# A recurrence of 3128 steps: output gates in two halves, the scan's second wait moved, 28 moving columns, no fillers

## The chip, the cores and the metric

The kernel runs on one core of a Trainium2 chip, in one launch. The metric is the device time of one execution in microseconds, as the median of the runs shown. A profiled execution gives the trace from which the rows below are read. Engines are called TensorE (PE in the profile, PEld for its weight loads), VectorE (DVE), ScalarE (ACT), GpSimd (POOL) and SyncE (SP).

## What is computed

The input is x (3125 x 256) with 50,000 edges. Four blocks follow each other, each adding to x what it computes from its layer norm: a graph convolution in four layers, a recurrence over the 3125 nodes in their order, a graph attention layer, and a mixture of 8 experts. The recurrence is what the change touches:

```python
def step(carry, xs):
    h, c = carry
    xi_t, xf_t, xg_t, xo_t = xs
    i_t = jax.nn.sigmoid(xi_t + h @ V_i)
    f_t = jax.nn.sigmoid(xf_t + h @ V_f)
    g_t = jnp.tanh(xg_t + h @ V_c)
    o_t = jax.nn.sigmoid(xo_t + h @ V_o)
    c_new = h * c + i_t * g_t
    h_new = o_t * jnp.tanh(c_new)
    return ((h_new, c_new), h_new)
```

The batch is 1, and h and c have 256 values. The gate f isn't used by c_new, so the kernel computes three gates (i, g, o). No step can begin before the one ahead of it has given h.

## The kernel before, in words

The program is a row of phases, with a barrier between them: norm, edges, graph convolution (`gcn_phase`), the recurrence (`cell_phase`, `scan_phase`, `add_phase`), norm, `max_phase`, `gat_phase`, norm, `expert_phase`. All engines are programmed by hand, each with its own stream; waits are on semaphores (`wait_ge`), and their order in the code is the order on the engine. The profile's line numbers are those of the code.

`cell_phase` leaves the products of x with the input weights for all steps in SBUF, as `preT`. `scan_phase` (line 961) then runs 782 loops of four steps (`SLOTS` = 4, slot number `b`), 3128 in all. h lies as two columns of 128 values, H[:, b, 0] ("low") and H[:, b, 1] ("high"). Each gate has a low and a high half too, and sigmoid is computed as a tanh with scaled weights.

TensorE. Gates are accumulated in PSUM: bank pair LO holds the low halves of the i and g gates, HI the high halves, OG both halves of the output gate. Each pair has two sides, each good for `STEPS` = 2 steps. `seed(side)` (line 1056) first writes the input products of the next two steps into a side, by matmuls with the identity, 4 of 96 columns for each of the three banks, one for each 32-row quadrant. `add(bank, j, b, k)` (line 1065) then adds the product of V with half k of H: 2 gate halves x 4 quadrants = 8 matmuls of 128 x 32 weights. The moving operand is one column of H, repeated W = 24 times, so all W result columns are alike and only the first is used. The order in a step is: wait for H low; add LO and HI with k = 0; wait for H high; add LO with k = 1 (then `lo_ready`), HI with k = 1 (`hi_ready`), OG with k = 0 and 1 (`o_ready`). In odd slots the seeds follow (lines 1091 to 1095). Last come fillers, matmuls of 128 bf16 columns into a bank that nobody reads: 11 in even slots, 2 in odd ones (lines 1097 and 1098).

ScalarE, per step: tanh of LO (line 999), of HI (1001), of both output halves in one instruction (1003), then the tanh of the new c, low (1005) and high (1007).

VectorE, per step: two scans that make c low (1031) and c high (1034), H low (1037), H high (1039), and the product h x c for the next step (1043), which increments `w_ready`. The first scan waits both for that semaphore and for line 999. In even slots a copy of two steps' input products into `stage` follows (1046), and once per loop a copy of H into `hist` (1048).

GpSimd meanwhile clears the matrix `countT` and adds 392 indirect transfers to it, for the attention block; that ends about a fifth of the way through the recurrence.

Of the kernel before, what the change touches and what calls it, by code (L numbers as in the profile page):

```python
# [30 lines left out]
BANK = 512  # L31
# [7 lines left out]
STEPS = 2  # L39
# [921 lines left out]
def scan_phase(nc, io, dr, preT, hist):  # L961
# [2 lines left out]

    W, FW = 24, 128
    FILL = (11, 2)
    with Phase(nc, "sc") as ph:
        V = ph.sb("V", [P, 2, 768])  # L970
        AB, C = ph.sb("AB", [P, 2, 2, 2]), ph.sb("C", [P, 2, 2])
        O, Tc, H = ph.sb("O", [P, 2]), ph.sb("Tc", [P, 2]), ph.sb("H", [P, SLOTS, 2])
        warm = ph.sb("warm", [P, BANK], BF16)
        stage, staged = ph.sb("stage", [P, 2, 6, STEPS]), ph.sem("staged")
        ident, made = transposer(nc, ph)
        idxT, cnt, idx, val = ph.sb("idxT", [P, EB], U32), ph.sb("cnt", [P, EB]), ph.sb("idx", [P, EG], U32), ph.sb("val", [P, EG])
        zeros, zero_ready, zeroed = ph.sb("zeros", [P, N]), ph.sem("zero_ready"), ph.sem("zeroed")
        LO, HI, OG = ph.ps("LO", [P, 2, BANK]), ph.ps("HI", [P, 2, BANK]), ph.ps("OG", [P, 2, BANK])
        junk = ph.ps("junk", [P, BANK])
        V_in, V_ready, cleared, w_ready = (ph.sem(k) for k in ("V_in", "V_ready", "cleared", "w_ready"))  # L980
        lo_ready, hi_ready, o_ready = (ph.sem(k) for k in ("lo_ready", "hi_ready", "o_ready"))
        iga_ready, igb_ready, ca_ready, cb_ready, ta_ready, tb_ready, ha_ready, hb_ready = (
            ph.sem(k) for k in ("iga_ready", "igb_ready", "ca_ready", "cb_ready", "ta_ready", "tb_ready", "ha_ready", "hb_ready"))
        lists_in, scattered, added, copied = (ph.sem(k) for k in ("lists_in", "scattered", "added", "copied"))
        block = ph.block()
        banks = ((LO, 0), (HI, 2), (OG, 4))

        @block.sync
        def _(sp):
            sp.dma_start(V[:, :, :], io["V"].rearrange("(k p) n -> p k n", p=P)).then_inc(V_in, 16)  # L990

        @block.scalar
        def _(act):
            with act.Fori(0, LOOPS) as i:
                for b in range(SLOTS):
                    t = i * SLOTS + b + 1
                    now = slice(b % STEPS * W, 2 * STEPS * W, STEPS * W)
                    act.wait_ge(lo_ready, t)
                    nc.scalar.activation(AB[:, 0, :, 0], LO[:, b // STEPS, now], ACT.Tanh).then_inc(iga_ready, 1)  # L999
                    act.wait_ge(hi_ready, t)  # L1000
                    nc.scalar.activation(AB[:, 1, :, 0], HI[:, b // STEPS, now], ACT.Tanh).then_inc(igb_ready, 1)
                    act.wait_ge(o_ready, t)
                    nc.scalar.activation(O[:, :], OG[:, b // STEPS, now], ACT.Tanh)  # L1003
                    act.wait_ge(ca_ready, t)
                    nc.scalar.activation(Tc[:, 0:1], C[:, 0, 1:2], ACT.Tanh).then_inc(ta_ready, 1)  # L1005
                    act.wait_ge(cb_ready, t)
                    nc.scalar.activation(Tc[:, 1:2], C[:, 1, 1:2], ACT.Tanh).then_inc(tb_ready, 1)  # L1007

        @block.vector
        def _(dve):  # L1010
            nc.vector.memset(AB[:, :, :, :], 0.0)
            nc.vector.memset(warm[:, :], 0.0)
            nc.vector.memset(hist[:, T_PAD:N, :], 0.0)
            nc.vector.memset(H[:, :, :], 0.0).then_inc(cleared, 1)
            dve.wait_ge(cleared, 1)

            nc.vector.memset(AB[:, :, 1, 1], 0.5)
            dve.wait_ge(V_in, 16)
            Vg = V[:, :, :].rearrange("p k (q g u) -> p (k q) g u", q=4, g=3)
            nc.vector.tensor_scalar_mul(Vg[:, :, 0:3:2, :], Vg[:, :, 0:3:2, :], 0.25).then_inc(V_ready, 1)  # L1020
            nc.vector.tensor_scalar_mul(Vg[:, :, 1, :], Vg[:, :, 1, :], 0.5).then_inc(V_ready, 1)
            nc.vector.tensor_copy(stage[:, 0, :, :], preT[:, :, 0:STEPS]).then_inc(staged, 1)
            dve.sem_inc(ha_ready, 1)
            dve.sem_inc(hb_ready, 1)
            dve.sem_inc(w_ready, 1)
            with dve.Fori(0, LOOPS) as i:
                for b in range(SLOTS):
                    t = i * SLOTS + b + 1
                    dve.wait_ge(w_ready, t)
                    dve.wait_ge(iga_ready, t)  # L1030
                    nc.vector.tensor_tensor_scan(C[:, 0, :], AB[:, 0, 0, :], AB[:, 0, 1, :], 1.0, ALU.add, ALU.mult)\  # L1031
                        .then_inc(ca_ready, 1)
                    dve.wait_ge(igb_ready, t)
                    nc.vector.tensor_tensor_scan(C[:, 1, :], AB[:, 1, 0, :], AB[:, 1, 1, :], 1.0, ALU.add, ALU.mult)\
                        .then_inc(cb_ready, 1)
                    dve.wait_ge(ta_ready, t)
                    nc.vector.scalar_tensor_tensor(H[:, b, 0:1], O[:, 0:1], 1.0, Tc[:, 0:1], ALU.add, ALU.mult).then_inc(ha_ready, 1)  # L1037
                    dve.wait_ge(tb_ready, t)
                    nc.vector.scalar_tensor_tensor(H[:, b, 1:2], O[:, 1:2], 1.0, Tc[:, 1:2], ALU.add, ALU.mult).then_inc(hb_ready, 1)
                    dve.wait_ge(ha_ready, t + 1)  # L1040
                    dve.wait_ge(hb_ready, t + 1)

                    nc.vector.tensor_tensor(AB[:, :, 0, 1], H[:, b, :], C[:, :, 1], ALU.mult).then_inc(w_ready, 1)  # L1043
                    if b % STEPS == 0:

                        nc.vector.tensor_copy(stage[:, 1 - b // STEPS, :, :], preT[:, :, bass.ds(i * SLOTS + b + STEPS, STEPS)])\
                            .then_inc(staged, 1)
                nc.vector.tensor_copy(hist[:, bass.ds(i * SLOTS, SLOTS), :], H[:, :, :])

        @block.tensor  # L1050
        def _(pe):
            pe.wait_ge(made, 2)
            pe.wait_ge(cleared, 1)
            pe.wait_ge(V_ready, 2)

            def seed(side):

                for bank, j in banks:
                    for q in range(4):
                        nc.tensor.matmul(bank[32 * q:32 * q + 32, side, 0:2 * STEPS * W], ident[:, 32 * q:32 * q + 32],  # L1060
                                         stage[:, side, j:j + 2, :].rearrange("p j s -> p (j s)").unsqueeze(2)
                                         .to_broadcast([P, 2 * STEPS, W]), start=True, stop=False, tile_position=(0, 32 * q),
                                         skip_group_check=True)

            def add(bank, j, b, k):

                for g in range(2):
                    col = (g * STEPS + b % STEPS) * W
                    gate, half = PLACE[j + g]
                    for q in range(4):  # L1070
                        c = q * 192 + gate * 64 + half * 32
                        last = nc.tensor.matmul(bank[32 * q:32 * q + 32, b // STEPS, col:col + W],  # L1072
                                                V[:, k, c:c + 32], H[:, (b - 1) % SLOTS, k:k + 1].to_broadcast([P, W]),
                                                start=False, stop=(k == 1), tile_position=(0, 32 * q), skip_group_check=True)
                return last

            for _ in range(20):
                nc.tensor.matmul(junk[:, :], warm[:, 0:P], warm[:, :], start=True, stop=True)
            pe.wait_ge(staged, 1)
            seed(0)  # L1080
# [557 lines left out]
```

## Time and profile before

| | us |
|---|---|
| median of 2 runs | 8657.1 |
| lowest and highest run | 8654.77, 8659.44 |
| the profiled execution's own time | 8662.01 |
| its span, first to last instruction | 8660.4 |
| mean granted TensorE clock, share of full | 0.89 |

The span is what a sum over instructions is made against; what lies around it is 1.6 us. Busy shares are over the whole span and average phases with different limits. A matmul record holds the latency from issue to the written result, so records overlap, and the issue rate is read from the starts.

### The profile page before, as it was taken

What the parts mean: (1) busy time and instruction counts of PE and PEld (TensorE: products, weight loads), DVE (VectorE), ACT (ScalarE), POOL (GpSimd) and SP (SyncE); (2) the same over time, 40 slices, a digit from 0 to 9 for tenths busy, and PEclk for the clock granted to TensorE, in tenths of its full rate; (3) what the DMA queues carried; (4) which work ended last, traced back from release to release, by engine and by line L of the source; (5) the groups of instructions that cost most, each with busy time, mean ns of one, the idle gap of its engine ahead of it and who ended that gap; (6) DMA issues with size and microseconds to landing.
All of it is one profiled execution on the core that took longest, in us unless ns stands there. A gap on an engine that the chain in (4) does not pass through costs nothing. (4 is left out here: it accounts for less than half of the span.)

```text
span 8660.4 us, 807149 instructions
## 1 busy us (share of the span) xinstructions
PE 7119.6 (82%) x366104; PEld 5809.4 (67%) x366104; DVE 3790.7 (44%) x20691; ACT 3075.5 (36%) x17349; POOL 1450.0 (17%) x1003
## 2 busy tenths in 40 slices
PE   3333329988999999999999999999999997048588
PEld 1000004446888889999999999999999996037466
DVE  3444410014444444444444444444444444769622
ACT  1223311112333334444444444444444442348322
POOL 1666650000466640000000000000000001000100
PEclk7555559999999999999999999999999998579699
DMA  5111137753211110000000000000000001575310
GB/s 219 5 3 5 5 64 272 265 205 142 72 0 0 0 0 0 0 0 0 0 0 0 0 0 0 0 0 0 0 0 0 0 0 57 211 128 161 92 50 21
DMA packets 266369, 428.76 MB, mean 50 GB/s; under 512 B 157208, under 2 KB 217072, under 8 KB 243076
## 3 DMA queue, kind: packets, MB, share of 16 engines
q1 hardware_dynamic: 126372, 304.92, 11.3%
q0 software_dynamic: 126768, 75.13, 6.2%
q10 hardware_dynamic: 13184, 48.21, 1.4%
q8 instruction: 17, 0.28, 0.0%
q14 instruction: 28, 0.23, 0.0%
HBM read 320.58 MB, written 107.57 MB: 49 GB/s over the span
## 5 line engine op out<-in xcount | busy, mean ns | idle before, releaser
L1072 PE MATMUL sc_HI<-sc_H,sc_V 128*32 128x24 f32 x100096 | 1945.8, 190 | 12.9 <-issue 4.6
L1072 PE MATMUL sc_LO<-sc_H,sc_V 128*32 128x24 f32 x100096 | 1946.3, 194 | 9.2 <-DVE sc_H L1037 5.9
L1072 PEld LDWEIGHTS sc_LO<-sc_H,sc_V 128*32 128x32 f32 x100096 | 1532.6, 109 | 456.5 <-DVE sc_H L1037 269.6
L1098 PE MATMUL sc_junk<-sc_warm 128*32 128x128 bf16 x20332 | 1656.5, 220 | 0.0
L1072 PE MATMUL sc_OG<-sc_H,sc_V 128*32 128x24 f32 x100096 | 1578.3, 193 | 8.1 <-issue 3.6
L1072 PEld LDWEIGHTS sc_HI<-sc_H,sc_V 128*32 128x32 f32 x100096 | 1537.9, 110 | 40.2 <-issue 15.2
L999 ACT ACTIVATE sc_AB<-sc_LO 128x2 f32<-128x2 f32 x3128 | 538.2, 172 | 2696.6 <-PE sc_LO L1072 2694.2
L1072 PEld LDWEIGHTS sc_OG<-sc_H,sc_V 128*32 128x32 f32 x100096 | 1301.2, 108 | 16.5 <-issue 15.1
L1031 DVE TENSOR_TENSOR_SCAN sc_C<-sc_AB 128x2 f32<-128x2 f32 x3128 | 505.6, 162 | 1780.1 <-ACT sc_AB L999 1780.1
L1098 PEld LDWEIGHTS sc_junk<-sc_warm 128*32 128x32 bf16 x20332 | 1241.3, 96 | 0.0
L1037 DVE SCALAR_TENSOR_TENSOR sc_H<-sc_O,sc_Tc 128x1 f32<-128x1 f32 x3128 | 497.9, 159 | 702.5 <-ACT sc_Tc L1005 702.5
L190 POOL DMA_INDIRECT s_count<-ed_val,ed_idx x392 | 702.0, 1791 | 373.7 <-DMA s_count<-ed_val,ed_idx 175.2
L299 PE MATMUL ed_dot_a<-ed_code 24*128 24x512 bf16 x392 | 228.6, 583 | 602.6 <-DVE ed_code L243 515.9
L323 POOL MEMSET ad_ident<- 128x128 f32 x1 | 0.2, 204 | 4077.6 <-POOLq L81 4077.6
L1003 ACT ACTIVATE sc_O<-sc_OG 128x2 f32<-128x2 f32 x3128 | 538.2, 172 | 384.9 <-PE sc_OG L1072 12.1
L1120 POOL DMA_INDIRECT s_countT<-sc_val,sc_idx x392 | 609.5, 1555 | 299.4 <-DMA s_countT<-sc_val,sc_idx 175.6
L1043 DVE TENSOR_TENSOR sc_AB<-sc_H,sc_C 128x2 f32<-128x2 f32 x3128 | 510.6, 163 | 327.0
L299 PEld LDWEIGHTS ed_dot_a<-ed_code 24*128 24x128 bf16 x392 | 39.6, 101 | 895.4 <-issue 586.8
L1005 ACT ACTIVATE sc_Tc<-sc_C 128x1 f32<-128x1 f32 x3128 | 607.5, 194 | 0.0
L1007 ACT ACTIVATE sc_Tc<-sc_C 128x1 f32<-128x1 f32 x3128 | 603.0, 193 | 0.0
L1060 PE MATMUL sc_LO<-sc_stage,sc_ident 128*32 128x96 f32 x12520 | 586.4, 258 | 0.0
L451 PE MATMUL gc_acc<-gc_cnt,gc_hs_slot 128*128 128x512 f32 (+3 forms) x1400 | 557.2, 550 | 2.9 <-DMA gc_cnt<-s_count 2.9
(225 smaller groups left out, 9013.8 us busy)
## 6 DMA issues: line engine op xcount, KB each, us to landing
gc_cnt<-s_count SPq DMA_DIRECT2D x100, 1600.0 KB, 6.7
s_count<-n_zeros ACTq DMA_DIRECT2D x25, 1600.0 KB, 37.6
s_countT<-sc_zeros POOLq DMA_DIRECT2D x25, 1600.0 KB
mx_cnt<-s_count SPq DMA_DIRECT2D x25, 1600.0 KB, 6.7
ga_ct<-s_countT SPq DMA_DIRECT2D x125, 320.0 KB, 3.0
ga_wh<-s_wh SPq DMA_DIRECT2D x125, 128.0 KB, 2.8
n_x<-s_x SPq DMA_DIRECT2D x75, 128.0 KB, 2.1
ga_srow<-s_q SPq DMA_DIRECT2D x1, 6400.0 KB, 23.0
```

Source lines behind the costliest of these rows:

```text
L190: nc.gpsimd.indirect_dma_start(out=count[:, :], out_offset=bass.IndirectOffsetOnAxis(ap=idx[:, j:j + 1], axis=0), in_=val[:, j:j + 1], in_ ...
L451: last = nc.tensor.matmul(acc[0:F, c:c + w], hs_slot[:, u, 0:F], cnt[:, u, c:c + w], start=False, stop=False, skip_group_check=True)
L999: nc.scalar.activation(AB[:, 0, :, 0], LO[:, b // STEPS, now], ACT.Tanh).then_inc(iga_ready, 1)
L1003: nc.scalar.activation(O[:, :], OG[:, b // STEPS, now], ACT.Tanh)
L1005: nc.scalar.activation(Tc[:, 0:1], C[:, 0, 1:2], ACT.Tanh).then_inc(ta_ready, 1)
L1007: nc.scalar.activation(Tc[:, 1:2], C[:, 1, 1:2], ACT.Tanh).then_inc(tb_ready, 1)
L1031: nc.vector.tensor_tensor_scan(C[:, 0, :], AB[:, 0, 0, :], AB[:, 0, 1, :], 1.0, ALU.add, ALU.mult)\
L1043: nc.vector.tensor_tensor(AB[:, :, 0, 1], H[:, b, :], C[:, :, 1], ALU.mult).then_inc(w_ready, 1)
L1060: nc.tensor.matmul(bank[32 * q:32 * q + 32, side, 0:2 * STEPS * W], ident[:, 32 * q:32 * q + 32], stage[:, side, j:j + 2, :].rearrange("p ...
L1072: last = nc.tensor.matmul(bank[32 * q:32 * q + 32, b // STEPS, col:col + W], V[:, k, c:c + 32], H[:, (b - 1) % SLOTS, k:k + 1].to_broadcas ...
L1098: nc.tensor.matmul(junk[0:32, 0:FW], warm[:, 0:32], warm[:, 0:FW], start=True, stop=True)
L1120: nc.gpsimd.indirect_dma_start(out=dr["countT"][:, :], out_offset=bass.IndirectOffsetOnAxis(ap=idx[:, j:j + 1], axis=0), in_=val[:, j:j + ...
```

## The change

Five things are done in `scan_phase`; nothing else is touched.

1. The bank pair OG becomes two pairs, OA (output gate, low half) and OB (high half), each with its semaphore. TensorE adds OA with k = 0 and 1, then OB. ScalarE activates the low half ahead of the low tanh of c, and the high half between the two tanh. `seed` writes n x STEPS x W columns, for n = 2, 2, 1, 1 gate halves: 16 matmuls instead of 12.
2. `add` takes a list of gates. Of HI with k = 0, gate 0 stays ahead of the wait for H high and gate 1 goes behind LO with k = 1.
3. The first scan no longer waits for `w_ready`. VectorE waits for it right after line 1043, and the wait is held by an increment of a semaphore `passed`.
4. W goes from 24 to 28.
5. The fillers go, and so does their bank; the 20 matmuls ahead of the loop write to LO.

```diff
-    W, FW = 24, 128
-    FILL = (11, 2)
+    W, FW = 28, 128
+    FILL = (0, 0)
...
-        LO, HI, OG = ph.ps("LO", [P, 2, BANK]), ph.ps("HI", [P, 2, BANK]), ph.ps("OG", [P, 2, BANK])
-        junk = ph.ps("junk", [P, BANK])
+        LO, HI, OA, OB = (ph.ps(k, [P, 2, BANK]) for k in ("LO", "HI", "OA", "OB"))
...
-        banks = ((LO, 0), (HI, 2), (OG, 4))
+        banks = ((LO, 0, 2), (HI, 2, 2), (OA, 4, 1), (OB, 5, 1))
+        spare = BANK // 2
...
-                    act.wait_ge(o_ready, t)
-                    nc.scalar.activation(O[:, :], OG[:, b // STEPS, now], ACT.Tanh)
+                    o = b % STEPS * W
+                    act.wait_ge(oa_ready, t)
+                    nc.scalar.activation(O[:, 0:1], OA[:, b // STEPS, o:o + 1], ACT.Tanh)
                     act.wait_ge(ca_ready, t)
                     nc.scalar.activation(Tc[:, 0:1], C[:, 0, 1:2], ACT.Tanh).then_inc(ta_ready, 1)
+                    act.wait_ge(ob_ready, t)
+                    nc.scalar.activation(O[:, 1:2], OB[:, b // STEPS, o:o + 1], ACT.Tanh)
                     act.wait_ge(cb_ready, t)
...
-                    dve.wait_ge(w_ready, t)
                     dve.wait_ge(iga_ready, t)
...
                     nc.vector.tensor_tensor(AB[:, :, 0, 1], H[:, b, :], C[:, :, 1], ALU.mult).then_inc(w_ready, 1)
+                    dve.wait_ge(w_ready, t + 1)
+                    dve.sem_inc(passed, 1)
...
-                for bank, j in banks:
+                for bank, j, n in banks:
                     for q in range(4):
-                        nc.tensor.matmul(bank[32 * q:32 * q + 32, side, 0:2 * STEPS * W], ident[:, 32 * q:32 * q + 32],
+                        nc.tensor.matmul(bank[32 * q:32 * q + 32, side, 0:n * STEPS * W], ident[:, 32 * q:32 * q + 32],
...
-            def add(bank, j, b, k):
-
-                for g in range(2):
+            def add(bank, j, b, k, gates=(0, 1)):
+
+                for g in gates:
...
                     add(LO, 0, b, 0)
-                    add(HI, 2, b, 0)
+                    add(HI, 2, b, 0, (0,))
                     pe.wait_ge(hb_ready, t)
                     add(LO, 0, b, 1).then_inc(lo_ready, 1)
+                    add(HI, 2, b, 0, (1,))
                     add(HI, 2, b, 1).then_inc(hi_ready, 1)
-                    add(OG, 4, b, 0)
-                    add(OG, 4, b, 1).then_inc(o_ready, 1)
+                    add(OA, 4, b, 0, (0,))
+                    add(OA, 4, b, 1, (0,)).then_inc(oa_ready, 1)
+                    add(OB, 5, b, 0, (0,))
+                    add(OB, 5, b, 1, (0,)).then_inc(ob_ready, 1)
```

## Rows read from the trace of the kernel before

**Rows 1.** The page: span, and busy time and share of each engine
```profile
span 8660.4 us, 807149 instructions
PE 7119.6 (82%) x366104; PEld 5809.4 (67%) x366104; DVE 3790.7 (44%) x20691; ACT 3075.5 (36%) x17349; POOL 1450.0 (17%) x1003
```

**Rows 2.** Line 999, once per step: count, ns min/median/max, first and last start
```profile
L999 ACT ACTIVATE sc_AB<-sc_LO x2464: 172/172/173, 3200.8 to 7198.6; 128x2 f32<-128x2 f32 x190
...
L999 ACT ACTIVATE sc_AB<-sc_LO x514: 172/172/173, 2239.9 to 3182.6; 128x2 f32<-128x2 f32 x172
```

**Rows 3.** Timeline of ScalarE, slot 1: start us, us, line, tiles, [idle before]
```profile
4002.62 0.17 ACT L999 ACTIVATE sc_AB<-sc_LO 128x2 f32<-128x2 f32 x1 [0.82 <-PE sc_LO L1072]
4002.78 0.17 ACT L1001 ACTIVATE sc_AB<-sc_HI 128x2 f32<-128x2 f32 x1
4003.07 0.17 ACT L1003 ACTIVATE sc_O<-sc_OG 128x2 f32<-128x2 f32 x1
4003.14 0.19 ACT L1005 ACTIVATE sc_Tc<-sc_C 128x1 f32<-128x1 f32 x1
4003.23 0.19 ACT L1007 ACTIVATE sc_Tc<-sc_C 128x1 f32<-128x1 f32 x1
```

**Rows 4.** Timeline of VectorE: end of a loop, then slot 1
```profile
4000.47 0.16 DVE L1043 TENSOR_TENSOR sc_AB<-sc_H,sc_C 128x2 f32<-128x2 f32 x1
4000.61 0.17 DVE L1048 COPY hist<-sc_H 128x8 f32 x1
...
4002.89 0.16 DVE L1031 TENSOR_TENSOR_SCAN sc_C<-sc_AB 128x2 f32<-128x2 f32 x1 [0.51 <-ACT sc_AB L999]
4002.98 0.16 DVE L1034 TENSOR_TENSOR_SCAN sc_C<-sc_AB 128x2 f32<-128x2 f32 x1
4003.37 0.16 DVE L1037 SCALAR_TENSOR_TENSOR sc_H<-sc_O,sc_Tc 128x1 f32<-128x1 f32 x1 [0.22 <-ACT sc_Tc L1005]
4003.46 0.16 DVE L1039 SCALAR_TENSOR_TENSOR sc_H<-sc_O,sc_Tc 128x1 f32<-128x1 f32 x1
4003.72 0.16 DVE L1043 TENSOR_TENSOR sc_AB<-sc_H,sc_C 128x2 f32<-128x2 f32 x1
```

**Rows 5.** Timeline of TensorE, slot 1: first start, to last end, xrecords
```profile
4001.96 0.33 PE L1072 MATMUL sc_LO<-sc_H,sc_V 128*32 128x24 f32 x16
4002.10 0.30 PE L1072 MATMUL sc_HI<-sc_H,sc_V 128*32 128x24 f32 x16
4002.23 0.31 PE L1072 MATMUL sc_LO<-sc_H,sc_V 128*32 128x24 f32 x14
...
4002.53 0.47 PE L1072 MATMUL sc_OG<-sc_H,sc_V 128*32 128x24 f32 x30
4002.85 0.38 PE L1060 MATMUL sc_LO<-sc_stage,sc_ident 128*32 128x96 f32 x8
...
4003.20 0.35 PE L1060 MATMUL sc_OG<-sc_stage,sc_ident 128*32 128x96 f32 x8
...
4003.58 0.22 PE L1072 MATMUL sc_LO<-sc_H,sc_V 128*32 128x24 f32 x3
```

**Rows 6.** Timeline of the attention stage: VectorE ends, ScalarE starts
```profile
7801.10 1.67 DVE L1375 SCALAR_TENSOR_TENSOR ga_e<-ga_srow,ga_t,ga_e 128x640 f32<-128x640 f32 x2
...
7802.81 1.27 ACT L1358 ACTIVATE ga_e<-ga_e 128x1280 f32<-128x1280 f32 x1 [0.28 <-DVE ga_e L1375]
```

**Rows 7.** Line 1026, VectorE's loop, from 4000.89 to 4000.93: register work behind the branch
```profile
L1026 DVEq FUSED_REGOPS  x1: 63/63/63, 4000.9 to 4000.9; - x1
```

**Rows 8.** Line 1030, the scan's extra wait, from 3200 to 7200
```profile
L1030 DVEq EVENT_SEMAPHORE  x2464: 21/21/21, 3201.0 to 7198.8; - x190
```

**Rows 9.** Stretches: busy us of PE, PEld, DVE, ACT, POOL; clock, DMA share, GB/s
```profile
3200.00:7200.00 4000.00, 4000.00 (x282178) 3649.87 (x282178) 1882.06 (x14172) 1687.74 (x12320) 0.00 (x0) 1.00 0.00 0
7795.00:7855.00 60.00, 51.18 (x408) 46.87 (x408) 59.90 (x72) 53.27 (x60) 0.00 (x0) 1.00 0.55 153
...
3187.80:3191.20 3.40, 1.30 (x68) 1.05 (x68) 0.56 (x4) 0.53 (x4) 0.00 (x0) 1.00 0.00 0
3191.20:3194.60 3.40, 3.40 (x200) 3.40 (x190) 1.11 (x9) 1.04 (x7) 0.00 (x0) 0.51 0.00 0
```

**Rows 10.** Timeline of TensorE at half clock, from 3192.9: output gate matmuls
```profile
3194.01 0.57 PE L1072 MATMUL sc_OG<-sc_H,sc_V 128*32 128x24 f32 x28
```

More of the change, by code:

```diff
@@ L977, in scan_phase @@
         zeros, zero_ready, zeroed = ph.sb("zeros", [P, N]), ph.sem("zero_ready"), ph.sem("zeroed")
-        LO, HI, OG = ph.ps("LO", [P, 2, BANK]), ph.ps("HI", [P, 2, BANK]), ph.ps("OG", [P, 2, BANK])
-        junk = ph.ps("junk", [P, BANK])
+        LO, HI, OA, OB = (ph.ps(k, [P, 2, BANK]) for k in ("LO", "HI", "OA", "OB"))
         V_in, V_ready, cleared, w_ready = (ph.sem(k) for k in ("V_in", "V_ready", "cleared", "w_ready"))
-        lo_ready, hi_ready, o_ready = (ph.sem(k) for k in ("lo_ready", "hi_ready", "o_ready"))
+        lo_ready, hi_ready, oa_ready, ob_ready, passed = (ph.sem(k) for k in ("lo_ready", "hi_ready", "oa_ready", "ob_ready", "passed"))
         iga_ready, igb_ready, ca_ready, cb_ready, ta_ready, tb_ready, ha_ready, hb_ready = (
@@ L1056, in seed @@
             def seed(side):
-                for bank, j in banks:
+                for bank, j, n in banks:
                     for q in range(4):
-                        nc.tensor.matmul(bank[32 * q:32 * q + 32, side, 0:2 * STEPS * W], ident[:, 32 * q:32 * q + 32],
-                                         stage[:, side, j:j + 2, :].rearrange("p j s -> p (j s)").unsqueeze(2)
-                                         .to_broadcast([P, 2 * STEPS, W]), start=True, stop=False, tile_position=(0, 32 * q),
+                        nc.tensor.matmul(bank[32 * q:32 * q + 32, side, 0:n * STEPS * W], ident[:, 32 * q:32 * q + 32],
+                                         stage[:, side, j:j + n, :].rearrange("p j s -> p (j s)").unsqueeze(2)
+                                         .to_broadcast([P, n * STEPS, W]), start=True, stop=False, tile_position=(0, 32 * q),
                                          skip_group_check=True)
-            def add(bank, j, b, k):
-                for g in range(2):
+            def add(bank, j, b, k, gates=(0, 1)):
+                for g in gates:
                     col = (g * STEPS + b % STEPS) * W
@@ L1077, in _ @@
             for _ in range(20):
-                nc.tensor.matmul(junk[:, :], warm[:, 0:P], warm[:, :], start=True, stop=True)
+                nc.tensor.matmul(LO[:, 1, :], warm[:, 0:P], warm[:, :], start=True, stop=True)
             pe.wait_ge(staged, 1)
@@ L1097, in _ @@
                     for _ in range(FILL[b % STEPS]):
-                        nc.tensor.matmul(junk[0:32, 0:FW], warm[:, 0:32], warm[:, 0:FW], start=True, stop=True)
+                        nc.tensor.matmul(LO[0:32, 1 - b // STEPS, spare:spare + FW], warm[:, 0:32], warm[:, 0:FW], start=True, stop=True,
+                                         skip_group_check=True)
         @block.gpsimd
```

## The prediction

> **What bounds the kernel now.** The page comes first: the span is 8660.4 us and TensorE is busy for 82% of it [rows 1]. That share says little, since it counts the fillers too. The question is how long one step of the recurrence is, because 3128 of them follow each other and each needs the H of the one before. The view of line 999 (the first gate activation, once per step) gives the count: from 3200.8 to 7198.6 us there are 2464 starts, so 3997.8 / 2463 = 1.623 us a step. Between 2240 and 3184 us, while GpSimd scatters, there are 514 in 944 us, 1.835 us each [rows 2]. All 3128 steps take about 5.2 ms, 60% of the span. The other stages aren't touched.
>
> So the chain inside one step has to be found. I take the timelines of ScalarE, VectorE and TensorE for a step in the middle, and call S the start of its first matmul, 4001.96 [rows 5]. Against S (us): first gate activation (line 999) 0.66, second (1001) 0.82, output gate (1003) 1.11, tanh of the first half of C (1005) 1.18, of the second (1007) 1.27 [rows 3]; scans 0.93 and 1.02, H low 1.41, H high 1.50 [rows 4]; next step's first matmul 1.62 [rows 5]. Two branches meet at line 1005: scan and output gate. Which comes last? The scan ends at 0.93 + 0.16 = 1.09, and 0.09 passes until 1.18. In the attention stage the same kind of hop, VectorE result to ScalarE start, takes 7802.81 - (7801.10 + 1.67) = 0.04 [rows 6]. So the scan would allow 1.13. The output gate starts at 1.11 and line 1005 follows it by 0.07, the spacing of two activations one behind the other. The output gate ends last, by about 0.05. The chain is: 48 matmuls, output gate at 1.11, + 0.07 (line 1005), + 0.23 (line 1037), + 0.21 (next matmul) = 1.62, the measured step.
>
> **The change part by part.** *Output gate in halves, low first.* Half of the 16 output matmuls no longer stand ahead of the low gate. Each matmul leaves two records. Thirty of them start between 4002.53 and 4002.53 + 0.47 - 0.19 = 4002.81 [rows 5], so 16 records are 0.15. The low gate moves from 1.11 to 0.96, and line 1005 to 1.03.
>
> *High-input half of one HI gate moved behind LO.* LO's second pass starts at S + 0.27; H high is ready well before. The 16 records of HI ahead of it take 4002.10 to 4002.23, 0.13 [rows 5]; half of them go behind, so LO is ready 0.065 earlier and line 999 starts at 0.60. HI itself has the same 32 matmuls ahead of it: line 1001 stays at 0.82.
>
> *The scan's second wait.* Line 1031 starts 4002.89 - (4002.62 + 0.17) = 0.10 after its activation, line 1034, with one wait, 4002.98 - (4002.78 + 0.17) = 0.03 [rows 3, 4]. The extra wait is an instruction of its own, one per step [rows 8], and costs 0.07. Without it the first scan is at 0.60 + 0.17 + 0.03 = 0.80, ends 0.96 and allows line 1005 at 1.00, behind the output gate's 1.03. Left in place it would give 1.07, so it is worth 0.04 here, and nothing in the kernel before.
>
> So an unhindered step is 1.03 + 0.23 + 0.21 = 1.47.
>
> *The high half.* Line 1001 at 0.82, second scan 1.02 to 1.18, second tanh 1.22. The new high output activation is ready at 1.11 (all 48 matmuls) and fits between the two tanh. H high: 1.22 + 0.23 = 1.45, done 1.61; 0.05 later (as for H low: 4003.37 + 0.16 to 4003.58) TensorE may load, at 1.66, which is 0.19 of the next step; LO's second pass has its place at 0.27 - 0.065 = 0.21. A margin of 0.02: I price it at nothing, and at 0.03 a step at the far end.
>
> *What the moved wait delays.* It now stands behind line 1043, and holds VectorE's queue until that product is written. Queued behind it are the stage or hist copy, the loop's end and the next scan. Line 1043 starts 0.26 after H high (4003.46 to 4003.72) [rows 4], so at 1.71, 0.24 into the next step (now 0.14). In three of four slots the copy fits before the scan at 0.80. The loop's end doesn't: line 1043 at 4000.47 is followed by the hist copy, the branch, and register work at 4000.9 of 0.06 [rows 4, 7], about 0.50 after line 1043, and another 0.05 to an issue. That had room to spare, as the scan came at 0.93 of its step. The new wait adds 0.16 (line 1043) + 0.04 (hop) + 0.02 (the wait, [rows 8]) less the 0.02 that the register work ran beside it: 0.20. Slot 0's scan can't start before 0.24 + 0.55 + 0.20 = 0.99, not 0.80. It ends at 1.15, line 1005 at 1.19, and the step takes 1.19 + 0.44 = 1.63. One slot in four gains nothing.
>
> VectorE also has a page against my reading. By the Trainium skill, VectorE: DVE Perf Modes, section The DRAIN you can't avoid, the pipeline flush happens anyway and the semaphore "costs nothing extra". By that rule the moved wait is free and slot 0 is as short as the others, the first rival below; the 0.07 between one wait and two [rows 3, 4] speaks against it.
>
> *28 columns instead of 24.* Four matmuls run side by side on four quadrants; a round of four records takes 0.13 / 4 = 0.033. At 2.4 GHz two passes of 24 columns stream in 0.020, of 28 in 0.023. Seeds of 96 columns take (4003.20 - 4002.85) / 4 = 0.087 a round against 0.080 of streaming [rows 5]: long rounds follow the columns, short ones something else. At half clock 28 records take 0.57 - 0.23 = 0.34, 0.05 a round against 0.04 of streaming [rows 10]. I take the columns as hidden (0.003 for the last one's end), and keep 0.0033 a round, 0.067 over the 20 rounds to the low gate, as the other end.
>
> *Seeds.* 112 columns in four rounds (0.10) and 56 in four (0.05): 0.6 instead of 0.52, from 0.89 to 1.48. The next step would start at 1.47, so 0.01 is lost in two slots of four. *Fillers.* They start when all the step's work is issued and are over before H; taking them out gives no time by itself. What they covered is the clock (third rival).
>
> **Sum.** Four slots: 1.63 + 3 x 1.47 + 0.02 = 6.06, or 1.515 a step. Saved: 1.623 - 1.515 = 0.108; times 3128 = 338 us. The stalls under the scatter, (1.835 - 1.623) x 514 = 109 us, come with its transfers and I leave them. Against the profiled execution's span 8660.4 that is 8322; the median 8657.1 lies 3 lower, so 8320 us. Own range, with steps of 1.49 to 1.54: 8240 to 8400.
>
> **Rivals.** First, the moved wait costs nothing at the loop's end: (4 x 1.47 + 0.02) / 4 = 1.475, 0.148 x 3128 = 463 less, 8194 us. For it: the queue may run the branch beside the wait. Against: the register work in the trace stands behind the waits. Chance 0.13.
>
> Second, the 28 columns are paid in every round: 1.515 + 0.067 = 1.582, 128 less, 8529 us, within 2%. The same result comes if the high half's small margin fails and each step waits 0.07 for H high. Against the former: the seeds' rounds. Chance 0.17 for both together.
>
> Third, on the other side: the clock. Today TensorE is full (4000.00 of 4000 us at clock 1.00). Without fillers the even steps leave it idle from about 1.04 to 1.47, some 85% busy over two steps. Does that keep 2.4 GHz? In the attention stage 60 us with 51.18 busy, 85%, ran wholly at 1.00. After 1.30 busy in 3.40 us, during a stall, the clock was at half for the next stretch and then back [rows 9]. At half clock, 20 rounds of 0.05 instead of 0.033 add 0.34 and later ends 0.04, so 1.85 a step; the steps with seeds are full of TensorE work, 24 x 0.05 and seed rounds twice as long, 4 x 0.19 + 4 x 0.1, so 2.36. Mean 2.1. It decides from 0.108 / (2.1 - 1.515) = 18% of the steps; at half of them the time is 8657 + (0.292 - 0.108) x 3128 = 9230 us. Against it also: the columns streamed over two steps rise. With an fp32 column counted four times (two records of two passes) they were 96 matmuls x 96 + 12 seeds x 384 + 13 fillers x 128 = 15488, and become 96 x 112 + 8 x 448 + 8 x 224 = 16128, in less time. Chance 0.08. The Trainium skill, TensorE: Matmul & The Clock Gate, The HAM clock gate, says that activity releases the throttle and idleness brings it back; it doesn't say whether quarter-filled fillers weigh like full rounds.
>
> **How the numbers follow.** Forecast 0.62, first rival 0.13, second 0.17, third 0.08. Range: from just under the first rival, 8175, to 8470, which leaves out the second rival's centre and the clock. About 2% is what a measurement of this kernel is asked to tell apart, so faster means under 8484: forecast, first rival, and a part of the second, 0.80; within 2% 0.12; slower 0.08.
>
> **What would show it.** Right: line 1005 0.07 behind the low output gate; the first scan 0.03 after line 999 in slots 1 to 3, and far more in slot 0; slot 0 near 1.6 and the others near 1.47; clock 1.00 from 2075 to the end of the scan. Wrong: all four slots alike; TensorE rounds of 0.036; H high's wait in front of LO's second pass; stretches of clock 0.5.

## The result, and the profile after

| | us |
|---|---|
| changed kernel, median of 2 runs | 8440.8 |
| lowest and highest run | 8440.24, 8441.28 |
| kernel before, median | 8657.1 |
| ratio, with its 95% interval | 0.9753 (0.9733 to 0.9772) |
| span of the profiled execution | 8438.6 |

The change makes the kernel 2.5% faster. It saves 216 us where I had forecast 338. The time lies within the forecast's range, but 41 us above the end of the likeliest case's own (8240 to 8400).

The page, and under it line 999, once per step, as in [rows 1, 2]:

```profile
span 8438.6 us, 794641 instructions
PE 6121.5 (73%) x358280; PEld 5032.8 (60%) x358292; DVE 4262.2 (51%) x20691; ACT 3412.8 (40%) x20477; POOL 1450.3 (17%) x1003
```

```profile
L999 ACT ACTIVATE sc_AB<-sc_LO x2463: 172/172/173, 3201.1 to 6998.7; 128x2 f32<-128x2 f32 x190
...
L999 ACT ACTIVATE sc_AB<-sc_LO x515: 172/172/173, 2241.1 to 3181.7; 128x2 f32<-128x2 f32 x172
```

After the scatter, 2462 intervals take 3797.6 us, 1.542 us a step instead of 1.623. Under the scatter there are 515 steps in the same 944 us, against 514 before [rows 2]: **nothing at all is gained there**. The saving comes from the other 2613 steps: (1.623 - 1.542) x 2613 = 212, and the measured saving is 216.

The average of 1.542 hides four different steps. ScalarE's timeline, from slot 3 (4001.64) to slot 2 of the next loop (4006.32):

```profile
4001.64 0.17 ACT L999 ACTIVATE sc_AB<-sc_LO 128x2 f32<-128x2 f32 x1 [0.66 <-PE sc_LO L1076]
4001.87 0.17 ACT L1001 ACTIVATE sc_AB<-sc_HI 128x2 f32<-128x2 f32 x1
4002.03 0.17 ACT L1004 ACTIVATE sc_O<-sc_OA 128x1 f32<-128x1 f32 x1
4002.09 0.20 ACT L1006 ACTIVATE sc_Tc<-sc_C 128x1 f32<-128x1 f32 x1
4002.19 0.17 ACT L1008 ACTIVATE sc_O<-sc_OB 128x1 f32<-128x1 f32 x1
4002.27 0.20 ACT L1010 ACTIVATE sc_Tc<-sc_C 128x1 f32<-128x1 f32 x1
4003.22 0.17 ACT L999 ACTIVATE sc_AB<-sc_LO 128x2 f32<-128x2 f32 x1 [0.75 <-PE sc_LO L1076]
...
4003.60 0.17 ACT L1004 ACTIVATE sc_O<-sc_OA 128x1 f32<-128x1 f32 x1
4003.78 0.20 ACT L1006 ACTIVATE sc_Tc<-sc_C 128x1 f32<-128x1 f32 x1
...
4004.83 0.17 ACT L999 ACTIVATE sc_AB<-sc_LO 128x2 f32<-128x2 f32 x1 [0.69 <-PE sc_LO L1076]
...
4006.32 0.17 ACT L999 ACTIVATE sc_AB<-sc_LO 128x2 f32<-128x2 f32 x1 [0.66 <-PE sc_LO L1076]
```

From one line 999 to the next (medians over the stretch after the scatter): slot 3 to 0 takes 1.578, 0 to 1 1.607, 1 to 2 and 2 to 3 1.491 each. The sum is 6.167, forecast 6.06. In slots 1 to 3 the low output gate (line 1004) is followed by the tanh of c (1006) after 0.06 to 0.07; in slot 0 (4003.60, 4003.78) the gap is 0.18: there the scan comes last. VectorE's timeline at the loop's end shows why:

```profile
4002.32 0.16 DVE L1039 SCALAR_TENSOR_TENSOR sc_H<-sc_O,sc_Tc 128x1 f32<-128x1 f32 x1
4002.50 0.16 DVE L1041 SCALAR_TENSOR_TENSOR sc_H<-sc_O,sc_Tc 128x1 f32<-128x1 f32 x1
4002.77 0.16 DVE L1045 TENSOR_TENSOR sc_AB<-sc_H,sc_C 128x2 f32<-128x2 f32 x1
4003.18 0.17 DVE L1052 COPY hist<-sc_H 128x8 f32 x1 [0.24 <-DVE sc_AB L1045]
4003.58 0.16 DVE L1033 TENSOR_TENSOR_SCAN sc_C<-sc_AB 128x2 f32<-128x2 f32 x1 [0.23 <-ACT sc_AB L999]
4003.66 0.15 DVE L1036 TENSOR_TENSOR_SCAN sc_C<-sc_AB 128x2 f32<-128x2 f32 x1
4004.01 0.16 DVE L1039 SCALAR_TENSOR_TENSOR sc_H<-sc_O,sc_Tc 128x1 f32<-128x1 f32 x1 [0.20 <-ACT sc_Tc L1006]
```

Before, the hist copy started 0.14 after the product [rows 4]; now 0.41, since the moved wait holds the queue. What moved is the wait together with the increment of `passed` behind it; no run parts the two. Behind the copy stand the branch and its register work (below), and the scan comes at 4003.58, where line 999 would have allowed 3.22 + 0.17 + 0.03 = 4003.42. The row puts this idle time down to line 999, which had been done for 0.19: the queue was late, not ScalarE.

TensorE's loop branch is new on the path. Its timeline from the start of slot 3 (4001.04) to the next loop's first matmuls, and the branch and register work of the two queues:

```profile
4001.04 0.33 PE L1076 MATMUL sc_LO<-sc_H,sc_V 128*32 128x28 f32 x16 [0.44 <-DVE sc_H L1039]
...
4001.62 0.30 PE L1076 MATMUL sc_OA<-sc_H,sc_V 128*32 128x28 f32 x12
...
4002.14 0.38 PE L1064 MATMUL sc_HI<-sc_stage,sc_ident 128*32 128x112 f32 x8
4002.34 0.29 PE L1064 MATMUL sc_OA<-sc_stage,sc_ident 128*32 128x56 f32 x8
4002.43 0.29 PE L1064 MATMUL sc_OB<-sc_stage,sc_ident 128*32 128x56 f32 x8
4002.62 0.33 PE L1076 MATMUL sc_LO<-sc_H,sc_V 128*32 128x28 f32 x16
```

```profile
L1085 PEldq COMPARE_BRANCH  x1: 208/208/208, 4002.3 to 4002.3; - x1
L1085 PEldq FUSED_REGOPS  x1: 44/44/44, 4002.5 to 4002.5; - x1
...
L1029 DVEq COMPARE_BRANCH  x1: 56/56/56, 4003.3 to 4003.3; - x1
L1029 DVEq FUSED_REGOPS  x1: 63/63/63, 4003.5 to 4003.5; - x1
```

H low starts at 4002.32 and the first matmul of the next loop at 4002.62, 0.30 later. In before the same pair was 4003.37 to 4003.58, 0.21 [rows 4, 5]. So 0.09 are lost: by the hop of the kernel before, H low would have let TensorE go on at 4002.53. The branch stands behind the seeds in the queue, takes 0.208, and the first matmul comes 0.16 after its end. The seeds by themselves are not what is late: the same 16 of them stand ahead of slot 2, with no branch, and there H low to the first matmul takes 0.224, in the median over the stretch, against 0.214 in slot 2 to 3, where nothing is in the way, and 0.306 at the loop's end.

Granted clock: 1.00 (2.4 GHz) both under the scatter and after it, but for one dip of the kind that the kernel before has too [rows 9].

```profile
3200.00:7000.00 3800.00, 3182.64 (x275918) 3020.56 (x275912) 2242.19 (x14166) 1959.36 (x14782) 0.00 (x0) 1.00 0.00 0
...
2240.00:3184.00 944.00, 798.62 (x57655) 709.11 (x57655) 489.02 (x2961) 400.95 (x3089) 615.57 (x422) 1.00 0.17 1
3184.40:3191.30 6.90, 5.46 (x266) 5.21 (x269) 2.60 (x16) 2.24 (x17) 0.00 (x0) 0.51 0.00 0
```

### The profile page after: what moved, and what is told of

Read it like the earlier page. It is cut to its first block and busy times, and to the rows that moved or that the text cites. A ratio compares the mean times of both kernels' runs of the same rounds, so it can differ in the third digit from the quotient of the medians.

```text
span 8438.6 us, 794641 instructions
## 1 busy us (share of the span) xinstructions
PE 6121.5 (73%) x358280; PEld 5032.8 (60%) x358292; DVE 4262.2 (51%) x20691; ACT 3412.8 (40%) x20477; POOL 1450.3 (17%) x1003
## 5 line engine op out<-in xcount | busy, mean ns | idle before, releaser
L1076 PE MATMUL sc_LO<-sc_H,sc_V 128*32 128x28 f32 x100096 | 1746.5, 197 | 780.2 <-DVE sc_H L1039 772.7
L1076 PE MATMUL sc_HI<-sc_H,sc_V 128*32 128x28 f32 x100096 | 1970.2, 194 | 10.9
L1076 PE MATMUL sc_OA<-sc_H,sc_V 128*32 128x28 f32 x50048 | 1198.7, 198 | 12.6 <-issue 1.1
L1076 PE MATMUL sc_OB<-sc_H,sc_V 128*32 128x28 f32 x50048 | 1086.6, 195 | 3.9 <-issue 2.1
L1076 PEld LDWEIGHTS sc_OA<-sc_H,sc_V 128*32 128x32 f32 x50048 | 897.4, 108 | 33.7 <-issue 25.9
L1033 DVE TENSOR_TENSOR_SCAN sc_C<-sc_AB 128x2 f32<-128x2 f32 x3128 | 508.1, 162 | 649.0 <-ACT sc_AB L999 621.3
L1076 PEld LDWEIGHTS sc_OB<-sc_H,sc_V 128*32 128x32 f32 x50048 | 799.6, 108 | 8.4 <-issue 6.6
L1064 PE MATMUL sc_LO<-sc_stage,sc_ident 128*32 128x112 f32 x12520 | 630.4, 272 | 0.0
L1001 ACT ACTIVATE sc_AB<-sc_HI 128x2 f32<-128x2 f32 x3128 | 538.8, 172 | 195.2 <-PE sc_HI L1076 29.1
L1064 PE MATMUL sc_HI<-sc_stage,sc_ident 128*32 128x112 f32 x12520 | 596.2, 259 | 0.0
L1036 DVE TENSOR_TENSOR_SCAN sc_C<-sc_AB 128x2 f32<-128x2 f32 x3128 | 501.8, 160 | 182.7 <-ACT sc_AB L1001 32.5
```

The source lines that it names most:

```text
L1064: nc.tensor.matmul(bank[32 * q:32 * q + 32, side, 0:n * STEPS * W], ident[:, 32 * q:32 * q + 32], stage[:, side, j:j + n, :].rearrange("p ...
```

## The experiments

Ratios are to the kernel before on the same chip, and "a to b" is the time from one line 999 to the next in the stretch after the scatter. The base of each edit, before or after, is named. My theory: the step's gain is the early low output gate; the loop's ends, of VectorE and TensorE, hold two of four slots; and the scatter's transfers set the pace while they last. The rivals: the moved wait brings part of the gain; the columns or the fillers carry it or cost it; or the loop's ends are no more than one late queue.

### 1. The moved wait alone, in the kernel before

```diff
-                    dve.wait_ge(w_ready, t)
...
+                    dve.wait_ge(w_ready, t + 1)
+                    dve.sem_inc(passed, 1)
```

> The kernel before with one edit: the scan's wait for w_ready moved behind line 1043. My theory: in the kernel before the output gate ends last, by 0.05 us, so the scan starting 0.07 earlier gives nothing, and the loop's end on VectorE still has room (earliest scan of slot 0 at 0.89 of its step, needed at 0.86 to 0.93): all slots stay at 1.62 us, time within 0.3% of before. Rival (the two waits were on the path): every step 0.07 shorter, 220 us less.

8662.0 us, ratio 1.0001 (0.9992 to 1.0011), all four slots 1.623. In the kernel before neither the scan nor the loop's end is last, so the move is worth nothing and costs nothing.

### 2. The low output gate kept late, in the kernel after

```diff
-                    act.wait_ge(oa_ready, t)
+                    act.wait_ge(ob_ready, t)
```

> The changed kernel, but ScalarE's low output activation waits for all 48 matmuls (ob_ready), as the single one did before. My theory: the early low output gate is the whole gain, so slots 1 and 2 go back from 1.491 to about 1.62 and the time to 8640 to 8700 us. Rival (the gain comes from LO being ready earlier and the scan's single wait): slots within 0.03 of 1.49.

8764.3 us, ratio 1.0106 (1.0089 to 1.0123): 1% slower than before, and slower than the 8640 to 8700 that I expected. The slots take 1.65 (0 to 1: 1.66):

```profile
4002.36 0.17 ACT L999 ACTIVATE sc_AB<-sc_LO 128x2 f32<-128x2 f32 x1 [0.70 <-PE sc_LO L1076]
4002.58 0.17 ACT L1001 ACTIVATE sc_AB<-sc_HI 128x2 f32<-128x2 f32 x1
4002.90 0.17 ACT L1004 ACTIVATE sc_O<-sc_OA 128x1 f32<-128x1 f32 x1
...
4004.01 0.17 ACT L999 ACTIVATE sc_AB<-sc_LO 128x2 f32<-128x2 f32 x1 [0.69 <-PE sc_LO L1076]
...
4005.66 0.17 ACT L999 ACTIVATE sc_AB<-sc_LO 128x2 f32<-128x2 f32 x1 [0.69 <-PE sc_LO L1076]
```

So unless the low gate starts before the high half's matmuls, nothing of the gain is left: it carries 1.65 - 1.491 = 0.16 in a free step (one that no loop's end holds up), and the rest of the change without it costs 0.03. That 0.03 is TensorE's: all 48 matmuls let the gate start 0.54 after line 999, so 0.60 + 0.54 = 1.14 into the step, where it was 1.11 before.

### 3. The wait moved back, in the kernel after

The reverse of experiment 1's diff, on the kernel after.

> The changed kernel with its wait put back: the first scan waits for w_ready and line 999, and nothing waits behind the product. My theory: the slot 0 step, 1.607 us in the changed kernel since VectorE's queue is late at the loop's end, falls to about 1.51, and each other slot rises by 0.01 to 0.04, as the scan is 0.07 later but had 0.05 of room to the output gate. Sum of four steps 6.167 to about 6.10 us, 20 to 50 us less than the changed kernel. Rival (the skill's rule that a semaphore costs nothing extra): slot 0 unchanged at 1.607, the others 0.07 longer, 150 us more.

8436.2 us, ratio 0.9738 (0.9722 to 0.9754), where I expected a gain over after. A miss. Three slots take 1.516: line 999 to the scan is longer by the second wait, but the step pays only 0.025 of it. Slot 3 to 0 takes 1.616: VectorE's loop end has gone, and TensorE's branch stands alone in its place, 0.10. The sum is 6.164, after's is 6.167. The moved wait wins in three slots what it loses in one; in a free step it is worth 0.025, where I had forecast 0.04.

### 4. Half as many branches on TensorE

```diff
-            with pe.Fori(0, LOOPS) as i:
-                for b in range(SLOTS):
+            with pe.Fori(0, LOOPS // 2) as ii:
+                for i in (ii * 2, ii * 2 + 1):
+                    for b in range(SLOTS):
```

> The changed kernel with TensorE's loop alone made twice as long (eight steps, half as many branches). My theory: the first gate of slot 0 comes 0.087 us late behind slot 3 (1.578 instead of 1.491) since TensorE's branch and register work sit behind the seeds and no filler or slack covers them; with half the branches every second such step falls to 1.49: 0.087 x 391 = 34 us less than the changed kernel, or somewhat less where slot 0's late scan on VectorE absorbs it. Rival (the seeds themselves hold slot 0 up): no change.

12214.8 us, ratio 1.4104 (1.4081 to 1.4128), where I expected some 34 us less than after. The page's queue of instructions, 1776 packets here against 17 in the kernel after; then TensorE's timeline, and a stretch in the columns of [rows 9]:

```profile
q8 instruction: 1776, 29.10, 1.1%
```

```profile
5005.34 0.44 PE L1076 MATMUL sc_LO<-sc_H,sc_V 128*32 128x28 f32 x16 [4.64 <-issue]
```

```profile
3200.00:7000.00 3800.00, 2377.70 (x153758) 2210.83 (x153758) 1279.58 (x7895) 1105.93 (x8238) 12.43 (x8) 0.71 0.02 3
```

On that queue 29.10 MB of instructions are fetched during the run instead of 0.28, and TensorE stops for 4.64 us with nothing to wait for but its own instructions. With those stops the granted clock falls to 0.71 on the mean. So this run says nothing about the branch. Its fetches come to 29.10 / 391 = 0.074 MB a loop, so it looks as if the body of four steps is kept and the one of eight is fetched again in each loop.

### 5. Half as many branches on VectorE

The same edit on VectorE's loop.

> The changed kernel with VectorE's loop alone made twice as long. My theory: slot 0's scan waits for VectorE's branch and register work, which the moved wait pushed back; every second slot 0 step falls from 1.607 to 1.49: 0.116 x 391 = 45 us less than the changed kernel. Rival (slot 0 is late for TensorE's sake alone): no change.

8453.7 us, ratio 0.9758 (0.9742 to 0.9775), no gain over after where I expected 45 us, 1.542 a step. The step 0 to 1 now takes 1.493 and 1.677 by turns, 3.170 together against 2 x 1.607: some gain, but its register work starts 0.273 after its branch instead of 0.190, and the slot 3 to 0 takes 1.581 and 1.613. The one saves 2 x 1.607 - 3.170 = 0.044 in two loops, the other costs 1.581 + 1.613 - 2 x 1.578 = 0.038. So nothing is won by fewer branches on VectorE. Why slot 3 to 0 grows in every second loop isn't shown.

### 6. The seeds in even slots, so that no seed stands ahead of TensorE's branch

```diff
+            nc.vector.tensor_copy(stage[:, 1, :, :], preT[:, :, STEPS:2 * STEPS]).then_inc(staged, 1)
...
-                        nc.vector.tensor_copy(stage[:, 1 - b // STEPS, :, :], preT[:, :, bass.ds(i * SLOTS + b + STEPS, STEPS)])\
+                        nc.vector.tensor_copy(stage[:, b // STEPS, :, :], preT[:, :, bass.ds(i * SLOTS + b + 2 * STEPS, STEPS)])\
...
-                    if b % STEPS == STEPS - 1:
+                    if b % STEPS == 0:
```

> The changed kernel with the seeds written in the even slots (one pair of steps further ahead, the stage copies too), so that nothing but the 48 matmuls stands ahead of TensorE's branch in slot 3. My theory (the branch sits behind the seeds and is what is late): slot 0's first gate comes 1.49 us after slot 3's, not 1.578, the other slots stay within 0.01, and 0.087 x 782 = up to 68 us go, about 57 of them outside the scatter. Rival (the branch costs its time wherever it stands): 1.578 stays.

8447.2 us, ratio 0.9756 (0.974 to 0.9772): a miss too, up to 68 us less were expected.

```profile
4000.56 0.17 ACT L999 ACTIVATE sc_AB<-sc_LO 128x2 f32<-128x2 f32 x1 [0.66 <-PE sc_LO L1077]
...
4002.25 0.17 ACT L999 ACTIVATE sc_AB<-sc_LO 128x2 f32<-128x2 f32 x1 [0.70 <-PE sc_LO L1077]
...
4003.74 0.17 ACT L999 ACTIVATE sc_AB<-sc_LO 128x2 f32<-128x2 f32 x1 [0.66 <-PE sc_LO L1077]
```

Slot 3 to 0 is a free step now (1.492), but 0 to 1 grew to 1.687. The two together are 3.179, and 1.578 + 1.607 = 3.185 in after. TensorE's delay had been hidden inside VectorE's, whose loop end alone fixes that sum.

### 7. The same, and the wait mixed

Experiment 6, and the wait behind the product in slots 0 to 2 only; in slot 0 it stands ahead of the scan again.

```diff
+                    if b == 0:
+                        dve.wait_ge(w_ready, t)
...
-                    dve.wait_ge(w_ready, t + 1)
-                    dve.sem_inc(passed, 1)
+                    if b < SLOTS - 1:
+                        dve.wait_ge(w_ready, t + 1)
+                        dve.sem_inc(passed, 1)
```

> As the kernel with early seeds, and the wait for w_ready stands behind the product in slots 0 to 2 and ahead of the scan for slot 0 alone. My theory: both late branches are gone; slot 0 to 1 takes about 1.52 (two waits), the other three 1.49, sum 6.00 instead of 6.167: 0.167 x 782 = 130 us, of which the scatter's stretch gives back a sixth: 8320 to 8340 us. Rival: VectorE's branch is late without the wait too, slot 0 to 1 at 1.6.

**8334.8 us**, ratio 0.9626 (0.9609 to 0.9642), as expected. VectorE's and ScalarE's timelines:

```profile
4001.20 0.16 DVE L1048 TENSOR_TENSOR sc_AB<-sc_H,sc_C 128x2 f32<-128x2 f32 x1
4001.32 0.17 DVE L1056 COPY hist<-sc_H 128x8 f32 x1
4001.84 0.16 DVE L1036 TENSOR_TENSOR_SCAN sc_C<-sc_AB 128x2 f32<-128x2 f32 x1 [0.34 <-ACT sc_AB L999]
```

```profile
4001.56 0.17 ACT L999 ACTIVATE sc_AB<-sc_LO 128x2 f32<-128x2 f32 x1 [0.66 <-PE sc_LO L1080]
...
4003.08 0.17 ACT L999 ACTIVATE sc_AB<-sc_LO 128x2 f32<-128x2 f32 x1 [0.69 <-PE sc_LO L1080]
...
4004.57 0.17 ACT L999 ACTIVATE sc_AB<-sc_LO 128x2 f32<-128x2 f32 x1 [0.66 <-PE sc_LO L1080]
...
4006.06 0.17 ACT L999 ACTIVATE sc_AB<-sc_LO 128x2 f32<-128x2 f32 x1 [0.66 <-PE sc_LO L1080]
```

The copy starts 0.12 after the product instead of 0.41, the scan of slot 0 comes 0.28 after line 999's start (0.17 + 0.11), and the slots are 1.516 and three times 1.491. Neither move alone gave anything (experiments 3 and 6); both together give 106 us over the kernel after. That two queues were late, one hiding the other, is shown by this.

### 8. The kernel before, without the scatter

Both this kernel and the next leave out the 392 indirect transfers into `countT`, so the counts for the attention block are missing from their results.

```diff
-                        nc.gpsimd.indirect_dma_start(
...
+                        pool.sem_inc(scattered, 16)
```

> The kernel before with the 392 indirect transfers of the recurrence left out (countT stays zero, so the attention sums lack their counts). My theory: the steps that ran beside them fall from 1.835 to 1.623 us, 109 us less than before, all of it in that stretch. Rival (the slower steps there come from something else, such as the clock or VectorE's port): no change.

8544.1 us, ratio 0.9865 (0.9848 to 0.9881), 115 us less; 581 steps between 2240 and 3184 us, all of 1.623.

### 9. The kernel after, without the scatter

> The changed kernel without the 392 indirect transfers (countT stays zero). My theory: beside the transfers a step keeps pace with them, one per 1.83 us in both kernels, so the change gained nothing there; without them those 515 steps fall to 1.542, 150 us less than the changed kernel, and the change against before, both without transfers, gives 0.081 x 3128 = 253 us instead of 216 to 220. Rival (a fixed stall per transfer): 109 us less, as in the kernel before.

8296.2 us, ratio 0.9582 (0.9566 to 0.9598), 145 us less than after. Line 999 there:

```profile
L999 ACT ACTIVATE sc_AB<-sc_LO x612: 172/172/173, 2239.9 to 3182.6; 128x2 f32<-128x2 f32 x153
```

Without transfers the change is worth 8544.1 - 8296.2 = 248 us, with them 216. In the stretch 612 steps instead of 515 run, and before 581 instead of 514. The scatter takes 97 x 1.542 = 150 us from the one and 67 x 1.623 = 109 from the other. How a transfer shows in the kernel after:

```profile
2804.95 1.55 POOL L1128 DMA_INDIRECT s_countT<-sc_val,sc_idx  x1 [0.30 <-issue]
...
2805.28 0.61 PE L1076 MATMUL sc_OA<-sc_H,sc_V 128*32 128x28 f32 x12
2805.59 0.20 PEld L1076 LDWEIGHTS sc_OA<-sc_H,sc_V 128*32 128x32 f32 x8 [0.19 <-issue]
2805.60 0.17 ACT L999 ACTIVATE sc_AB<-sc_LO 128x2 f32<-128x2 f32 x1 [1.14 <-PE sc_LO L1076]
```

The transfer starts at 2804.95. The 12 output matmul records start over 0.61 - 0.19 = 0.42 us, where the same 12 of the quiet step above took 0.30 - 0.19 = 0.11; TensorE's loads stand still until 2805.59 with nothing named but issue, and line 999, whose matmuls were issued before, comes at 2805.60, after 1.14 of idle time instead of 0.66. The trace also holds the time at which each semaphore was raised: `lo_ready` came at 2805.58, so ScalarE waited for TensorE and went on 0.02 after it, as it does in every step. Counted over all 392 transfers of the kernel after, TensorE, ScalarE and VectorE together start about 4500 instructions between 0.25 and 0.30 us after a transfer's start, 110 between 0.50 and 0.55, and 3850 between 0.70 and 0.75; the kernel before has the same hole of about 0.25 us (4150, 280, 4100). Nearly all of these are TensorE's records, of matmuls and loads. Taken alone, VectorE has no hole: it starts 200 instructions between 0.35 and 0.60 after a transfer's start. So the pause is shown for TensorE alone.

A transfer doesn't cost a fixed time: 150 / 392 = 0.38 us of each in the kernel after, 109 / 392 = 0.28 in the one before. Nor do steps and transfers go one for one, though transfers in a row start 1.85 apart while a step takes 1.83 on the mean. A pause, which comes 0.37 after its transfer's start, can be counted to the step in which it falls, from one line 999 to the next. In the kernel before, 124 steps hold no pause and take 1.62, and 384 hold one and take 1.90. In the kernel after, 183 hold none (1.49 in the median), 270 hold one and still take 1.90, and 61 hold two and take 2.28. Other runs here bear out that a stretch under the scatter hardly follows the step: 508 steps in the same stretch with free steps of 1.65 (experiment 2), 518 with a mean step of 1.50 (experiment 7), 514 to 517 in all others but experiment 4's. Why a step with one pause takes 1.90 in both kernels, and what stops TensorE, stays open; other spacings of the transfers weren't tried.

### 10. 24 columns and 32 columns, in the kernel after

```diff
-    W, FW = 28, 128
+    W, FW = 24, 128
```

> The changed kernel with W = 24. My theory: a round of four records stays at 0.032 to 0.033 us, slots 1 and 2 shorten by 0.003 only, the seeds by 0.06 where they hold nobody up, and slot 3 by up to 0.06 as TensorE's branch comes earlier: 10 to 50 us less. If the clock stays at 1.00, the 28 columns were not needed for it. Rival (columns are paid in each round): 0.067 less in every slot, 200 us. Rival on the clock: stretches at 0.5 and a slower kernel.

8452.5 us, ratio 0.975 (0.9733 to 0.9766). Free steps take 1.489 to 1.490, 0.002 less than with 28, and the clock stays at 1.00: 28 columns cost nothing that matters, and the clock doesn't need them. I had expected 10 to 50 us less, since TensorE's branch comes earlier; slot 3 to 0 does fall to 1.568, but 0 to 1 grows to 1.619, and their sum stays where VectorE's loop end holds it. With W = 32:

> The changed kernel with W = 32. My theory: rounds stay at 0.033, slot 2 within 0.005 of 1.491; the seeds' end at about 1.56 now holds up the step behind slot 1 (1.56) and behind slot 3 (1.64): 0.12 us in four steps, 90 us more. Rival (columns paid in each round): every slot 0.067 longer, 200 us more.

8513.9 us, ratio 0.9817 (0.9801 to 0.9833). Slots 3 to 0, 0 to 1, 1 to 2, 2 to 3 take 1.608, 1.584, 1.564, 1.495. The step from slot 1 to 2 is free with 28 columns and has the seeds in front of it: their matmuls, 128 columns wide now, hold it up by 0.07. So the columns bind by way of the seeds, not in the rounds.

### 11. The kernel before without fillers

```diff
-    FILL = (11, 2)
+    FILL = (0, 0)
```

> The kernel before without its 13 fillers per two steps and nothing else. My theory: fillers take no time from a step, which stays at 1.62; whether the clock stays at 1.00 with 24 columns and steps of 1.62 us is what the run shows. TensorE is idle a third of even steps; the attention stage held the clock at 85% busy. If it holds: 8650 to 8665 us. Rival: the clock falls for stretches, and the kernel is several per cent slower; then the 28 columns did the fillers' work in the change.

8668.1 us, ratio 0.9996 (0.9986 to 1.0005), all slots 1.623. Its stretch:

```profile
3200.00:6900.00 3700.00, 3001.91 (x246109) 2636.55 (x246100) 1744.41 (x13104) 1561.09 (x11394) 0.00 (x0) 1.00 0.00 0
```

With TensorE busy for 3001.91 of 3700 us, 81%, the granted clock is still 1.00. The fillers did nothing for the time, nor for the clock. The one part of the change without a run of its own is the second, the half of HI that goes behind LO.

## Why the prediction came out as it did

**Right.** *"The output gate ends last, by about 0.05"*: shown by experiments 1 and 2. The wait was worth nothing before (1). Line 999 comes 0.60 after the first matmul of its step (4001.64 against 4001.04) and line 1001 at 0.83, as worked out; the first scan follows line 999 by the shorter hop in slots 1 to 3; the high tanh starts at 1.23 (forecast 1.22) and the high output activation fits ahead of it. The columns are hidden (10), and the fillers bring neither time nor clock (11). The shape is the one I gave: one late slot of 1.607 (forecast 1.63), because the moved wait delays VectorE's loop end.

**Mis-sized or wrong.** The saving falls short by 338 - 216 = 122 us. Three terms carry it:

- *"The stalls under the scatter ... come with its transfers and I leave them."* This step was wrong. I kept 109 us of stalls and let the 514 steps gain 0.108 each. They gained nothing: 0.108 x 514 = 55 us. Shown by the two counts and by experiments 8 and 9, where the stalls grew from 109 to 150 us.
- *"So an unhindered step is 1.03 + 0.23 + 0.21 = 1.47."* It is 1.491. I let the low output gate start when its matmuls are done, S + 0.96; it starts at 0.99 (4002.03 - 4001.04; 0.983 in the median). TensorE decides that, and not ScalarE: line 1004 starts 0.023 after the semaphore `oa_ready` is raised, in each of the 3128 steps, as lines 999 and 1001 do after theirs. The error lies in pricing 8 of the 16 output matmuls at half of what their records span. From line 1001 to the output gate, 16 matmuls with one semaphore took 4003.07 - 4002.78 = 0.29 before [rows 3]. With a semaphore for each half the first 8 take 0.16 (4001.87 to 4002.03), and all 16 take 0.32 (4002.58 to 4002.90 in experiment 2). So the low gate came 0.13 earlier instead of 0.15. Whether the second semaphore or the second bank costs this, no run separates. Over four steps this is 4 x 1.491 - (4 x 1.47 + 0.02) = 0.064 of the 0.107.
- *"Four slots: 1.63 + 3 x 1.47 + 0.02 = 6.06"*. The sum of the slots 3 to 0 and 0 to 1 is 3.185, or 0.203 above two free steps, where the loop's end was priced at 0.16. That is the other 0.04. From the product to the scan I had 0.55 + 0.20 = 0.75; it is 4003.58 - 4002.77 = 0.81: the moved wait puts the copy back by 0.41 - 0.14 = 0.27, and not by 0.20. And TensorE's branch, behind the seeds, is late too, by 0.09. I had not looked at that. It costs nothing next to VectorE's (6), but it keeps the wait's return from paying (3).

Per step: (1.542 - 1.515) x 2613 = 70 us from the last two terms, and 55 from the first; 338 - 125 = 213, measured 216. The likeliest case's own range, steps of 1.49 to 1.54, nearly takes in the step of 1.542, but not what the scatter did. That the time still lies within the wider range, 29 us from its end, is in part luck: that end was drawn to leave rivals out, and not for the scatter.

**The rivals.** The first (the moved wait free, 8194) is wrong: two slots together are 0.203 late, and VectorE's queue stood still behind the product. The sentence of the Trainium skill, VectorE: DVE Perf Modes, section The DRAIN you can't avoid, that the semaphore "costs nothing extra", doesn't cover this: the product's own increment may be free, but a wait for it on the same queue put 0.24 of idle time ahead of the copy. Experiment 7 comes close to the steps which that rival priced, 1.497 on the mean against 1.475, and takes 8334.8 and not 8194: the longer step makes 0.022 x 2613 = 57 of the difference, and a scatter stretch without a gain would make 0.148 x 515 = 76. The second (columns, or H high's margin) is wrong: rounds didn't lengthen (10), and free steps of 1.491 leave no wait of 0.07. The third (clock) is wrong: 1.00 at 84% busy, and 81% in (11). The Trainium skill, TensorE: Matmul & The Clock Gate, The HAM clock gate, is borne out in one point, that idleness brings the throttle back: in experiment 4, with stops of 4.64 us, the mean is 0.71, while gaps of a few tenths in every step did nothing.

## What to carry over

Take the critical path slot by slot in an unrolled loop: the average of 1.542 hid steps of 1.491 and 1.607. A wait that is moved off one instruction blocks everything queued behind its new place; put it where the queue ends in slack, and look for the second late queue before judging the fix, since either repair alone measured as nothing here and both gave 106 us. And where another engine's transfers already stretch the steps, don't count a shorter step's gain there before a run has shown it: here it was nothing.

## What the runs showed of the hardware

- Doubling TensorE's loop body from four steps to eight raised the instructions fetched from 0.28 to 29.10 MB and the time to 1.41 times that of the kernel before (experiment 4).
- TensorE's branch at the loop's end takes 0.208 us, and in the kernel after the first matmul comes 0.16 after its end. It stands behind the seeds: without them in front it starts 0.32 earlier in the step (6). VectorE's branch is 0.056, but its register work starts 0.19 after the branch's start, and 0.27 with a body twice as long (5).
- An activation starts 0.023 us after TensorE's semaphore is raised, in every step of both kernels. 8 matmuls that end in a semaphore of their own take 0.16 from the semaphore before, 16 take 0.29.
- Each indirect transfer of GpSimd goes with a pause of about 0.25 us in TensorE's starts; VectorE's go on. The 392 of them cost 115 us in the kernel before and 145 in the one after (8, 9).
